# Moving the float32 products of layers 1 and 2 to other places among the single-pass products of a CIN tower

**Profiler page.** One profiled execution on the slowest core, in us unless ns is written; L12 is line 12 of the kernel. 1 busy time (PEld: TensorE's weight loads), 2 busy tenths in 40 slices (PEclk: granted clock), 3 DMA queues, 4 the chain that ended last, 5 costly groups with the idle time before them and its releaser, 6 DMA issues.

```text
span 1163.1 us, 15978 instructions
## 1 busy us (share of the span) xinstructions
PE 1136.4 (98%) x4646; PEld 812.2 (70%) x4646; DVE 944.0 (81%) x1730; ACT 912.1 (78%) x3208; POOL 420.6 (36%) x292
## 2 busy tenths in 40 slices
PE   6989999999999999999999999999999999999999
PEld 5865676676767767676767867676777867677636
DVE  3768889898996789989897698989898688989840
ACT  3565688888886789898987689888888688889931
POOL 6888887462716036280817018081000000000000
PEclk8999999999999999999999999999999999999979
DMA  6435333223334232322343332232233422121020
GB/s 247 108 78 149 92 107 95 73 80 99 103 94 132 93 88 76 105 77 83 81 123 95 128 89 88 76 93 73 87 109 104 146 69 88 58 65 37 1 109 1
DMA packets 55162, 107.57 MB, mean 92 GB/s; under 512 B 8577, under 2 KB 27777, under 8 KB 54178
## 3 DMA queue, kind: packets, MB, share of 16 engines
q1 hardware_dynamic: 38242, 83.05, 22.7%
q10 hardware_dynamic: 8640, 21.38, 5.3%
q0 software_dynamic: 8192, 2.11, 2.1%
HBM read 100.41 MB, written 6.10 MB: 92 GB/s over the span
## 4 chain that ended last, share of the span: by engine, by line
PE 79%; ACT 10%; issue 0%; DVE 0%; ACTq 0%
PE acc L612 18%; PE y_act_ps L707 12%; PE y_act_ps L709 12%; PE y_act_ps L708 12%; ACT batch_sb L394 9%; PE small_ps L649 5%; PE g_ps L635 5%; PE y_dve_ps L709 4%; PE y_dve_ps L707 4%; PE y_dve_ps L708 4%; PE small_ps L629 1%; PE y_act_ps L738 1%; ACT x1h L346 1%; PE y_act_ps L750 0%; PE y_dve_ps L738 0%
## 5 line engine op out<-in xcount | busy, mean ns | idle before, releaser
L394 ACT ACTIVATE batch_sb<-y_act_ps,x0t_sb 128x128 f32<-128x128 f32 x3072 | 823.6, 439 | 161.7 <-PE y_act_ps L709 160.1
L311 POOL DMA_INDIRECT xg<-in_table,rows_chunk x256 | 398.6, 1557 | 75.5 <-issue 73.3
L562 DVE SCALAR_TENSOR_TENSOR batch_sb<-y_dve_ps,x0t_sb,batch_sb 128x128 f32<-128x128 f32 x1024 | 287.2, 342 | 150.5 <-PE y_dve_ps L709 150.2
L707 PE MATMUL y_act_ps<-w1h,x1h 128*128 128x512 f32 x768 | 357.7, 466 | 8.0 <-DVE x1l L496 6.7
L709 PE MATMUL y_act_ps<-w1h,x1l 128*128 128x512 f32 x768 | 302.7, 394 | 0.0
L708 PE MATMUL y_act_ps<-w1l,x1h 128*128 128x512 f32 x768 | 301.8, 393 | 0.0
L612 PE MATMUL acc<-z,w_sb 128*128 128x512 f32 (+1 forms) x578 | 258.0, 568 | 2.9 <-DVE z L467 2.9
L584 DVE TENSOR_TENSOR acc<-acc,batch_sb 128x1536 f32<-128x1536 f32 x128 | 223.9, 1749 | 0.0
L707 PEld LDWEIGHTS y_act_ps<-w1h,x1h 128*128 128x128 f32 x768 | 145.1, 189 | 78.9 <-ACT batch_sb L394 24.5
L708 PEld LDWEIGHTS y_act_ps<-w1l,x1h 128*128 128x128 f32 x768 | 145.5, 189 | 50.4 <-issue 27.3
L709 PEld LDWEIGHTS y_act_ps<-w1h,x1l 128*128 128x128 f32 x768 | 144.9, 189 | 32.9
(11 more groups left out here) (71 smaller groups left out, 604.1 us busy)
## 6 DMA issues: line engine op xcount, KB each, us to landing
xs<-x_scratch SPq DMA_DIRECT2D x124, 512.0 KB, 3.4
w_sb<-in_w ACTq DMA_DIRECT2D x52, 256.0 KB, 3.6
x_scratch<-xg SPq DMA_DIRECT2D x62, 96.0 KB, 2.9
g_sb<-in_w ACTq DMA_DIRECT2D x2, 2048.0 KB, 16.7
xg<-in_table,rows_chunk POOLq DMA_INDIRECT x256, 3.0
xi<-x_scratch SPq DMA_DIRECT2D x15, 256.0 KB
xs<-x_scratch SPq DMA_DIRECT2D x15, 256.0 KB, 8.1
batch_sb<-in_w ACTq DMA_DIRECT2D x3, 1024.0 KB, 6.9
```

The costliest lines, as they stand in the source:

```text
L311: nc.gpsimd.indirect_dma_start(out=xg[:, s, j * DIM:(j + 1) * DIM], out_offset=None, in_=table, in_offset=bass.IndirectOffsetOnAxis(ap=row ...
L394: last = nc.scalar.activation(batch_sb[:, b, i, n * H:(n + 1) * H], y_act_ps[i][:, n * H:(n + 1) * H], ACT.Copy, scale=scale_of(k, q, f))
L562: last = nc.vector.scalar_tensor_tensor(out=slot, in0=y_dve_ps[j % 2][:, n * H:(n + 1) * H], scalar=scale_of(k, q, f), in1=slot, op0=ALU.m ...
L707: nc.tensor.matmul(unit_ps[:], x1h[:, k % 2, cols], high, start=True, stop=False)
```

**Starting point.**

- median of three runs: 1159.46 us (1158.97 to 1160.32)
- the profiled execution: 1164.96 us, its span 1163.1 us
- mean granted clock of TensorE: 0.987
- TensorE products busy: 1136.4 us (98%)
- VectorE busy: 944.0 us (81%)
- ScalarE busy: 912.1 us (78%)
- GpSimd busy: 420.6 us (36%)
- products with x2 (L635, to `g_ps`): 124 records, 65.8 us busy
- W2 parts (L649): 512 records, 65.2 us busy
- ScalarE waiting for a unit's last product: 160.1 us in 190 waits
- VectorE waiting for a unit's last product: 150.2 us in 118 waits
- TensorE waiting for VectorE's split of x1: 6.7 us in three waits, the longest 3.5 us

**Task.**

```python
e = jnp.stack([tbl_0[ids[:, 0]], ..., tbl_63[ids[:, 63]]], axis=1)      # 512 x 64 x 16
x_vec = e
for W, b in ((W0, b0), (W1, b1), (W2, b2)):                              # 128 x (64*64 | 128*64 | 128*64)
    z = jnp.einsum('bhd,bfd->bhfd', x_vec, e).reshape(B, h * f, d)
    x_vec = jnp.einsum('oc,bcd->bod', W, z) + b[None, :, None]
    outs.append(x_vec.sum(axis=2))
h = jnp.concatenate([*outs, dense_ctx], axis=1)
h = relu(h @ W_top1 + b_top1); h = relu(h @ W_top2 + b_top2); y = h @ W_top3
```

**Change tried.** The four products with x2 of a chunk move to the places of four layer-0 items, right behind each (in the last chunk, which has no items, they stand alone at the same places). The 16 parts of W2 go in eight pairs. The masks for the first two products are made at the end of the chunk before, those for the last two earlier in the chunk; ScalarE's copies follow. Three waits between the users of one PSUM bank (`small_ps`) are placed anew.

```diff
-G_AFTER = {20: 0, 25: 1, 30: 2, 34: 3}
+
+G_AFTER_1 = {8: 0, 12: 1, 16: 2, 25: 3}
+G_AFTER = {1: 0, 6: 1, 11: 2, 22: 3}
 X0T_AFTER = 29
-W2_AFTER = [40 + 3 * p // 2 for p in range(W2P)]
-MAKE_BD_AFTER = {1: 0, 3: 1, 5: 2, 6: 3}
-COPY_G_AFTER = {5: 0, 6: 1, 7: 2, 8: 3}
+W2_AFTER = [u for u in (33, 40, 42, 47, 49, 54, 57, 60) for _ in range(2)]
+MAKE_BD_AFTER = {12: 0, 13: 1}
+MAKE_BD_BEHIND_AFTER_1 = {2: 2, 4: 3}
+MAKE_BD_BEHIND_AFTER = {1: 2, 3: 3}
+COPY_G_AFTER_1 = {2: 0, 3: 1, 4: 2, 6: 3}
+COPY_G_AFTER = {0: 0, 2: 1, 3: 2, 6: 3}
...
-                    if k > 0 and j in COPY_G_AFTER:
-                        copy_g(k - 1, COPY_G_AFTER[j])
-                        if COPY_G_AFTER[j] == NQ - 1:
+                    copy_after = COPY_G_AFTER_1 if k == 1 else COPY_G_AFTER
+                    if k > 0 and j in copy_after:
+                        copy_g(k - 1, copy_after[j])
+                        if copy_after[j] == NQ - 1:
...
-                    if k > 0 and j in MAKE_BD_AFTER:
-                        make_bd(k - 1, MAKE_BD_AFTER[j])
-                    if k == NCHUNK - 1 and BATCHES - 4 <= j < BATCHES - 2:
-                        make_bd(k, j - (BATCHES - 4))
+                    behind = MAKE_BD_BEHIND_AFTER_1 if k == 1 else MAKE_BD_BEHIND_AFTER
+                    if k > 0 and j in behind:
+                        make_bd(k - 1, behind[j])
+                    if j in MAKE_BD_AFTER:
+                        make_bd(k, MAKE_BD_AFTER[j])
...
                 if q == NQ - 1:
-                    if k < NCHUNK - 2:
-
-                        pe.wait_ge(x0t_ready, k + 4)
...
-                    if k > 0 and u in G_AFTER:
-                        make_g(k - 1, G_AFTER[u])
+                    g_after = G_AFTER_1 if k == 1 else G_AFTER
+                    if k > 0 and u in g_after:
+                        make_g(k - 1, g_after[u])
                     if k < NCHUNK - 1 and u == X0T_AFTER:
                         s = (k + 1) % GC
+
+                        pe.wait_ge(s2_ready, k)
...
                     if k % GC == 0 and k > 0 and u in W2_AFTER:
-                        use_w2(k // GC - 1, W2_AFTER.index(u))
+
+                        pe.wait_ge(x0t_ready, k + 3)
+                        for p in range(W2P):
+                            if W2_AFTER[p] == u:
+                                use_w2(k // GC - 1, p)
```

**After the run.** Change in run time: +1.2%.

The changed kernel takes 1173.43 us (median of four runs, 1173.10 to 1173.56), the kernel before 1159.22 us in the same session: a ratio of 1.012, 95% interval 1.0103 to 1.0138. It is 14.2 us slower. The profiled execution before had a lower clock behind its last chunk (that stretch took 54.3 us, 48.3 us after), so the two spans differ by 8.2 us only. The ratios leave out two runs that were far slower at a low clock, one of the kernel with the early copy (5478 us, clock 0.20) and one of the kernel before (1638 us, 0.65), while three of the ten runs of each of the last two kernels of the table, near 1162 us at 0.99, pull their ratios towards 1.

A forecast was written before the change was run, and what follows sets the result against it. The prediction took TensorE to bound the kernel where the change acts; -3.0 us for fewer excursions, nothing for the masks and +1.2 us behind chunk 0 gave -1.8 us, 1157.7 us. It predicted 1157.5 us, range 1153 to 1161.5.

The forecast's parts named there:

- fewer excursions: TensorE, products with x2 and W2 parts: fewer changes to float32 products save 3.6 us at most, taken as 3.0 us.
- two masks that fit into VectorE's room at the end of a chunk: VectorE ahead of the split: masks of 0.68 us each, 1.8 us of room for some 1.3 us, nothing lost.
- a little lost behind chunk 0: TensorE's longest wait for the split, taken to be behind chunk 0, where masks are new work: adds 1.2 us.
- almost without idle time: TensorE in the middle chunks: goes from one product to the next nearly without pause, so it bounds the kernel there.
- The price of an excursion: TensorE, change from layer 1's single-pass products to full float32 products: costs some 0.05 us each.
- W2 in pairs: Three chunks with W2 parts: pairing saves seven excursions in each, 1.0 us in all.
- The strongest way to the other side: Chunk boundaries: pauses and late masks eat VectorE's room, 14 each lose 0.4 us net, 1165 us; chance of slower 0.17.

The follow-up runs named there:

- the kernel with the early copy: Changed kernel with third product's mask and second product's copy each one batch earlier, last chunk as before: 1156.81 us, ratio 0.9996.
- the last two kernels of the table: Changed kernel, last chunk as before, with mask and second copy one batch earlier (1156.8 us), or instead the third product five units later (1156.9 us).

**Why the prediction was wrong.**

The prediction said 1157.5 us, slightly faster, from three terms: fewer excursions (changes from the single-pass products to float32 products and back), two masks that fit into VectorE's room at the end of a chunk, and a little lost behind chunk 0. The kernel took 1173.4 us, 14.2 us more than before.

**The main cause.** The third product with x2 of each chunk was placed (behind the item after unit 11) where neither its mask nor its bank can be ready. VectorE makes the mask last in batch 1, which it can begin only when TensorE has finished unit 7; from there it needs 5.0 us (467.11 to 472.11), while TensorE needs 4.2 us for four units and the item (467.1 to 471.30). ScalarE's copy of the product before, out of the same bank, stands behind batch 2 and ended 0.14 us ahead of the mask. TensorE stood 0.95 us in each of 13 chunks; with what the chunk lost beside it, 1.05 us (the eight units from unit 8 on, which now hold this product, took 1.87 us more than before, and 0.82 us more with the wait gone). 13 x 1.05 is 13.7 us, against a net loss of 14.2 us. That it is this wait is shown: with mask and copy each one batch earlier (and the last chunk as before) the kernel took 1156.8 us, with the product five units later 1156.9 us, and the chunk fell from 64.70 us to 63.63 and 63.64 us.

**The second loss.** In the last chunk the third product waited 2.45 us for the same copy, behind ScalarE's backlog, and ScalarE then stood. The chunk took 55.9 us instead of 52.4; with the old places in this chunk alone it took 52.4 us again, and where the mask was already early the median time fell by 3.65 us with them.

**The step that failed.** The prediction took TensorE to go from an item straight to the product with x2, "almost without idle time", and looked only at the split among the things that VectorE delivers. The wait for the mask and the copy stood in its sum at nothing, without a reason. It did not ask, for the new place of each product, when VectorE and ScalarE reach the mask and the copy it waits for. In the old places of a middle chunk the masks had ended 2.4 us or more and the copies 1.1 us or more ahead of the product, so TensorE met no such wait there. The profile before did hold one, 0.56 us in the last chunk, which was a hint that the copies can come last.

**What was right.** The price of an excursion for the products with x2 was forecast at 0.05 us: without the waits a chunk is 0.18 us shorter than before, 0.045 us for each of four. The two late masks do fit: the split ended 1.2 us before the next chunk's first product, and TensorE's wait for it stayed at 6.7 us.

**A term that did not come.** The prediction took the longest of TensorE's three waits for the split to lie behind chunk 0 and added 1.2 us there for the new masks. That reading was wrong: the longest lies inside chunk 0, in front of its second half, and the one behind chunk 0 is 2.10 us, before and after alike. The two rows in the kernel before:

```profile
75.05 0.64 PE L707 MATMUL y_act_ps<-w1h,x1h 128*128 128x512 f32 x1 [3.55 <-DVE x1l L496]
119.62 0.79 PE L707 MATMUL y_act_ps<-w1h,x1h 128*128 128x512 f32 x1 [2.10 <-DVE x1l L496]
```

Chunk 0 took 78.53 us before and 78.62 us after, so nothing was lost.

**A term too large.** W2 in pairs was put at 1.0 us by the same price. Alone it made no difference (1158.9 us, ratio 1.0003 with 0.9992 to 1.0013): a pair takes 1.80 us with what it costs the unit behind it, two single parts 2 x 0.91 us, and a chunk with W2 took 77.73 us in pairs against 77.74 us before. So the change has some 2.3 us to give (13 x 0.18), 0.2% of the time, and even with all waits removed that much is not resolved in the times (0.9978 to 1.0015).

**The strongest way to the other side** was named as pauses and late masks that eat the room before the split. The direction came, by another way: that room held, with the late masks in place, in the kernels that took 1157 us.

**The sum of the trace.** 13.7 for the wait, 3.6 for the last chunk, -2.3 for the excursions and -0.9 for chunk 1 give 14.1 us. That it meets the 14.2 us of the medians so closely is partly luck: the -0.9 comes from the clock of the two profiled executions and is no gain of the change. Chunk 1 began at a lower clock in the one before (65.40 us) and at full clock in the one after (64.46 us). Between two executions that both had full clock there, chunk 1 took 64.15 us with W2 in pairs alone and 64.46 us with the whole change, 0.3 us more, and the times were 1157.96 and 1173.10 us, 15.1 us apart.

The Trainium skill, "PSUM — Partial Sum Buffer", section "Engine vs sequencer instructions", says that products start and complete in program order. This trace agrees: from the end of the item at 471.30 us until the late product at 472.25 us TensorE started nothing, though ScalarE had emptied the bank for unit 12, the next in order, at 468.9 us.

**What to carry to other kernels.**

When work moves to an earlier place in an engine's order, list everything it waits for and work out when each producer reaches it, counted from the event that starts that producer; the waits in the profile of the old place say little on it, since the producers were through there when the work came up. A wait in a profile names only the producer that came last: if another ends just ahead of it (here 0.14 us), curing the named one gives back little (0.26 of 0.96 us), so compare the end times of all producers before judging by an experiment with one of them.

**What the runs showed of the hardware.**

A float32 product of 512 columns between single-pass ones costs 0.045 us more alone than behind another float32 product (a quarter of 63.82 less 63.64 us), while joining W2 parts of four 128-column products saves 0.02 us or less. A wait of 0.95 us at TensorE cost the chunk 1.05 us: from the start of the product that had waited to that of the next unit the rows show 0.54 us (472.25 to 472.79), and 0.46 us where there was no wait (465.30 to 465.76).

The length of chunk 1 changes by up to 1.7 us between executions (64.1 to 65.8 us), also between two kernels that do not differ there, and the granted clock goes with it. In the five profiled executions with 65.4 us or more, single-pass products near the start of the chunk start 0.43 us apart at a clock of 0.50 (1.2 GHz); in the three with 64.5 us or less they start 0.23 us apart behind the first one, at 1.00 (2.4 GHz). In all eight TensorE had stood 2.10 us for the split just before, so that wait alone does not decide it.
